# A four-layer block with routed experts: route in three parts, pieces of the norms moved between steps, returned rows added group by group

### What is the reference?

```
x = x + 0.5 * ffn_0(norm(x))      # 8 experts, weights by a "golden zone" of a sigmoid router, all experts computed
x = x + attention_0(norm(x))      # 16 heads, 64 landmarks, iterative inverse
x = x + 0.5 * ffn_0(norm(x))
x = x + 0.5 * ffn_1(norm(x))      # 32 experts, top 4 of each row, and a shared expert
x = x + attention_1(norm(x))      # windows of 128, step 64
x = x + 0.5 * ffn_1(norm(x))

# the routing of ffn_0
inh = sigmoid(x @ Wr / temperature)
in_zone = (inh >= 0.5 - log(4/3)) & (inh <= 0.5)
dist = abs(inh - 1/e)
w = exp(-dist / 0.1) * in_zone
no_expert = sum(w) < 1e-8
fb_w = top-2 of exp(-dist / 0.3), scaled to sum 1
w = where(no_expert, fb_w, w);  w = w / max(sum(w), 1e-8)
```

### What was edited?

The route of ffn_0 is cut in three parts (groups 0; 1; 2 and 3) instead of two (0; 1 to 3), loses three operations, and its pieces are spread over steps 0 to 11. Transposes, copies, powers, splits and the pieces of the sorted layer's routing get other places. The first stage loads two groups of x ahead of the first weights and the other two behind them, runs a Silu on a spare number first, and adds matmuls that nothing reads on TensorE. The returned rows are added group by group, in the next stage's list, with that stage's statistics. The powers of the next groups stand at other places among GpSimd's transfers.

```diff
-        for g in range(NG):
-            SP.dma_start(x[:, 4 * g:4 * g + 4, :], xr[:, 4 * g:4 * g + 4, :]).then_inc(*x_loaded[g].inc)
+        def load_x(g):
+            SP.dma_start(x[:, 4 * g:4 * g + 4, :], xr[:, 4 * g:4 * g + 4, :]).then_inc(*x_loaded[g].inc)
+        load_x(0)
+        load_x(1)
...
+        def keep_warm(n, b):
+            for _ in range(n):
+                PE.matmul(b[:, 0:P], ident[:, :], ident[:, :], start=True, stop=True)
...
-            PARTS = ((0, 1), (1, NG))
+            PARTS = ((0, 1), (1, 2), (2, NG))
...
 # Sorted: at which step of a group each piece stands
-            SOON = dict(variance=0, normalised=1, transposes=1, copy=2, logits=2, split=3, scores=3, top=3, hot=4, counted=4,
-                        exp=4, rank=4, weights=5, rows=5, low=6, count=6, tiles=7, table=8)
-            SPREAD = dict(SOON, top=4, hot=5, counted=5, weights=6, rank=6, rows=7, low=10)
+            SOON = dict(variance=0, normalised=1, transposes=2, copy=3, logits=3, split=4, scores=4, top=4, hot=5, counted=5,
+                        exp=5, rank=5, weights=6, rows=6, low=7, count=7, tiles=8, table=9)
+            SPREAD = dict(SOON, top=5, hot=6, counted=6, rank=6, weights=7, rows=7, low=9)
+            ROUNDS = dict(variance=0, normalised=1, transposes=2, copy=2, logits=3, split=3, scores=3, top=3, hot=4, counted=4,
+                          exp=4, rank=5, weights=5, rows=5, low=6, count=6, tiles=7, table=8)
...
-            def pool_dispatch(self, g, part):
+            def pool_dispatch(self, g, powers_after):
                 POOL.wait_ge(*rows_ready(g + 1))
-                for t in range(4):
-                    POOL.indirect_dma_start(sorted_rows, bass.IndirectOffsetOnAxis(self.row_of[:, g, 4 * part + t:4 * part + t + 1], 0),
-                                            rows_x[:, 4 * g + t, :], None).then_inc(*dispatched.inc)
+                for i in range(4 * TOPK):
+                    if i == powers_after and g < NG - 1:
+                        self.norm.power(g + 1)
+                    POOL.indirect_dma_start(sorted_rows, bass.IndirectOffsetOnAxis(self.row_of[:, g, i:i + 1], 0),
+                                            rows_x[:, 4 * g + i % 4, :], None).then_inc(*dispatched.inc)
...
 # tiles(), at its end: taken out
-                    for g in range(NG):
-                        xg = x[:, 4 * g:4 * g + 4, :]
-                        DVE.wait_ge(*back_loaded[g](1))
-                        DV(DVE.tensor_tensor(xg, back[g][:, :, 0, :], xg, ALU.add))
-                        DV(DVE.tensor_tensor(xg, back[g][:, :, 1, :], xg, ALU.add))
-                        DVE.wait_ge(*pair_added(g + 1))
-                        DVE.tensor_tensor(xg, pair[g], xg, ALU.add).then_inc(*combined.inc)
...
+            def pool_pair(self, g):
+                POOL.wait_ge(*self.back_here[g])
+                POOL.tensor_tensor(self.pair[g], self.back[g][:, :, 2, :], self.back[g][:, :, 3, :], ALU.add).then_inc(*pair_added.inc)
+            def vector_combine(self, g):
...
 # ffn0, GpSimd
-                    for g in range(NG):
-                        for part in range(4):
-                            if (g, part) in ((0, 2), (1, 1), (2, 1)):
-                                srt.norm.power(g + 1)
-                            srt.pool_dispatch(g, part)
+                    for g, transfers in enumerate((6, 4, 3, 0)):
+                        srt.pool_dispatch(g, transfers)
 # ffn0, ScalarE
                 if first:
-                    for i in range(4):
-                        high_part(fresh[i], i)
+                    SCL.activation(primed[:, :], off_center[:, :], ACT.Silu)
                 norm.copy(0)
                 SCL.wait_ge(*norm.ready(0))
                 SCL.copy(x_high[:, 0:GW], xnT[:, 0:GW]).then_inc(*x_high_ready.inc)
+                if first:
+                    high_part(fresh[0], 0)
+                    high_part(fresh[1], 1)
                 FFN0.scalar_route(0)
                 norm.copy(1)
+                if first:
+                    high_part(fresh[2], 2)
+                    high_part(fresh[3], 3)
...
 # ffn0, VectorE
-                later_at = {5: ("read",), 6: ("powers", "zone"), 7: ("best", "two", "weights")}
+                for piece in ("powers", "cubes"):
+                    assert next(routes[0]) == piece
+                routed_at = {0: ((0, "zone"), (0, "best"), (0, "two")), 1: ((0, "weights"),), 2: ((1, "read"),), 3: ((1, "powers"),),
+                             4: ((1, "cubes"), (1, "zone")), 5: ((1, "best"),), 6: ((1, "two"),), 7: ((1, "weights"), (2, "read")),
+                             8: ((2, "powers"), (2, "cubes")), 9: ((2, "zone"),), 10: ((2, "best"), (2, "two")), 11: ((2, "weights"),)}
...
 # ffn0, TensorE
                 if first:
+                    keep_warm(9, bank[5])
+                else:
+                    keep_busy(5, bank[5])
+                norm.transposes(0)
+                keep_warm(2, bank[5])
+                if first:
                     PE.wait_ge(*route_loaded(2))
-                norm.transposes(0)
                 FFN0.logits(0, norm)
                 norm.transposes(1)
+                keep_warm(3, bank[5])
...
-                    if s in (1, 2):
-                        norm.transposes(s + 1)
-                    if 2 <= s < 5:
-                        FFN0.logits(s - 1, norm)
+                    if s in (3, 4):
+                        norm.transposes(s - 1)
+                    if s in (1, 5, 6):
+                        FFN0.logits({1: 1, 5: 2, 6: 3}[s], norm)
...
 # attn1, GpSimd
-                for g in range(NG):
-                    norm.power(g)
+                for g in range(NG + 1):
+                    if g < NG:
+                        earlier.pool_pair(g)
+                    if g > 0:
+                        norm.power(g - 1)
...
                 for b in range(B):
-                    for part in range(4):
-                        if (b, part) in ((0, 1), (1, 0), (1, 3)):
-                            srt.norm.power(b + 1 + (part == 3))
-                        srt.pool_dispatch(b, part)
+                    srt.pool_dispatch(b, 5)
 # attn1, VectorE and TensorE
-                        norm.statistics(g, updated[g])
+                        earlier.vector_combine(g)
+                        norm.statistics(g, earlier.combined[g])
...
+                PE.wait_ge(*earlier.back_here[0])
+                keep_busy(5, bank[5])
```

More of the change, by code:

```diff
@@ L70, in build @@
         zeros = sb("zeros", [P, ROW])
-        off_center = sb("off_center", [P, 1])
+        off_center, primed = sb("off_center", [P, 1]), sb("primed", [P, 1])
         stats = sb("stats", [P, NT, 6])
@@ L264, in logits @@
                 PE.wait_ge(*norm.ready(g))
-                if g:
-                    PE.wait_ge(*route_exp_in(1))
+                if g in (1, 2):
+                    PE.wait_ge(*route_exp_in(g))
                 for t in range(4 * g, 4 * g + 4):
@@ L287, in route @@
                 ids, N = slice(4 * lo, 4 * hi), 4 * (hi - lo)
-                z, inh, w, fb = (r[k][:, ids, 0:8] for k in "abcd")
-                total, has, none = (red[k][:, ids] for k in "abc")
+                z, spot, w, fb = (r[k][:, ids, 0:8] for k in "abcd")
+                total, none = (red[k][:, ids] for k in "ab")
                 def all8(ap2):
@@ L297, in route @@
                 yield "read"
-                DVE.wait_ge(*route_exp_done(3 * n + 1))
-                DV(DVE.tensor_scalar(inh, z, 0.5, 0.5, ALU.mult, ALU.add))
                 DVE.wait_ge(*route_exp_done(3 * n + 3))
-                DVE.tensor_scalar(z, inh, LOWER, None, ALU.is_ge)
                 DV(DVE.tensor_scalar(w, fb, -1.0, 1.0, ALU.mult, ALU.add))
-                DV(DVE.reciprocal(w, w))
+                DVE.reciprocal(w, w)
+                DV(DVE.tensor_scalar(spot, z, 2.0 * LOWER - 1.0, None, ALU.is_ge))
                 DV(DVE.scalar_tensor_tensor(out=fb, in0=fb, scalar=1.0, in1=w, op0=ALU.add, op1=ALU.mult))
-                DVE.scalar_tensor_tensor(out=z, in0=inh, scalar=UPPER, in1=z, op0=ALU.is_le, op1=ALU.mult)
+                yield "powers"
+                DVE.scalar_tensor_tensor(out=z, in0=z, scalar=2.0 * UPPER - 1.0, in1=spot, op0=ALU.is_le, op1=ALU.mult)
                 DV(DVE.tensor_tensor(w, fb, fb, ALU.mult))
                 DV(DVE.tensor_tensor(w, w, fb, ALU.mult))
-                yield "powers"
                 DV(DVE.tensor_tensor(w, w, z, ALU.mult))
+                yield "cubes"
                 DV(DVE.tensor_reduce(out=total, in_=w, axis=AX, op=ALU.add))
                 DVE.tensor_scalar(none, total, 1e-8, None, ALU.is_lt)
-                DVE.tensor_scalar(has, total, 1e-8, None, ALU.is_ge)
                 for t in range(4 * lo, 4 * hi):
@@ L629, in tiles @@
                 back = [home.rearrange("p (t n d) -> p t n d", n=TOPK, d=D)
```

(92 more changed lines are left out.)

10 lines of the change are left out of this document (4 added, 6 removed).

### What does the profiler show before the change?

The page is one execution under the profiler, slowest core; times in us unless marked ns, Lnnn a source line. Parts: engine busy times, 40 slices in busy tenths (PEclk is TensorE's granted clock), DMA queues, the critical chain, the costliest instruction groups (busy, mean ns, idle before and its releaser), DMA issues.

```text
span 994.4 us, 18605 instructions
## 1 busy us (share of the span) xinstructions
PE 741.8 (75%) x6240; PEld 617.9 (62%) x6240; DVE 555.6 (56%) x1694; ACT 425.6 (43%) x1104; POOL 493.3 (50%) x488
## 2 busy tenths in 40 slices
PE   4799988899999797789877777706655795777760
PEld 3678746599777675678766666604555684666650
DVE  5655576578577667777633343336556662434324
ACT  3557546655255354455114555502522221555540
POOL 5545630046460054545744777751144573577773
PEclk9989979999799787998898999957855797999995
DMA  9999999300320220001123343260001112333426
GB/s 244 217 221 218 205 219 216 79 4 4 104 68 1 63 87 1 29 30 45 50 57 91 104 112 110 74 221 1 1 26 32 42 56 78 88 108 109 110 63 221
DMA packets 125757, 94.73 MB, mean 95 GB/s; under 512 B 10496, under 2 KB 116480, under 8 KB 125664
## 3 DMA queue, kind: packets, MB, share of 16 engines
q1 hardware_dynamic: 113472, 71.19, 30.6%
q0 software_dynamic: 10176, 21.65, 6.5%
q10 hardware_dynamic: 2016, 0.69, 0.3%
HBM read 34.12 MB, written 59.38 MB: 94 GB/s over the span
## 4 chain that ended last, share of the span: by engine, by line
PE 50%; DVE 21%; ACT 10%; issue 7%; POOL 7%; DMA 3%; SPq 1%; ACTq 0%; DVEq 0%; POOLq 0%
POOL sorted_rows L436 5%; PE banks L1602 5%; ACT y L700 5%; PE banks L797 4%; PE banks L1081 4%; PE banks L778 4%; DVE t_low L718 3%; PE banks L1631 3%; PE banks L1649 3%; PE banks L779 2%; PE banks L780 2%; ACT t_high L677 2%; PE banks L389 2%; PE banks L390 2%; PE banks L391 2%
## 5 line engine op out<-in xcount | busy, mean ns | idle before, releaser
L666 POOL DMA_INDIRECT expert_rows<-y,goal x190 | 181.9, 957 | 101.5 <-issue 60.8
L436 POOL DMA_INDIRECT sorted_rows<-rows_x,row_of x128 | 126.0, 985 | 78.9 <-DVE row_of L491 42.1
L778 PE MATMUL banks<-routed_high,t_high 128*128 x192 | 59.9, 312 | 64.7 <-DVE t_low L718 64.6
L962 ACT ACTIVATE ys<-banks,wtab 128x128 f32<-128x128 f32 x256 | 73.0, 370 | 72.6 <-PE banks L1081 65.5
L389 PE MATMUL banks<-x_high,w_high 128*128 128x512 f32 x192 | 89.0, 463 | 0.0
L892 POOL TENSOR_TENSOR x<-ys,x 128x512 f32<-128x512 f32 x44 | 56.2, 1278 | 64.1 <-ACT ys L962 63.9
L1081 PE MATMUL banks<-w,hT 128*128 128x128 f32 x512 | 74.6, 292 | 14.6 <-DVE hT L1003 14.6
L778 PEld LDWEIGHTS banks<-routed_high,t_high 128*128 128x128 f32 x192 | 37.1, 193 | 76.2 <-issue 76.2
L1081 PEld LDWEIGHTS banks<-w,hT 128*128 128x128 f32 x512 | 70.0, 204 | 21.1 <-DVE hT L1003 17.8
L735 DVE TENSOR_TENSOR h<-sg,banks 128x512 f32<-128x512 f32 x48 | 33.0, 687 | 87.5 <-ACT sg L684 87.5
L210 PE MATMUL banks<-ident,rows_x 128*128 128x128 f32 x96 | 21.3, 362 | 80.5 <-DVE rows_x L202 48.1
(11 more groups left out here) (295 smaller groups left out, 1944.0 us busy)
## 6 DMA issues: line engine op xcount, KB each, us to landing
sorted_rows<-zeros SPq DMA_DIRECT2D x32, 1120.0 KB, 17.3
tile<-sorted_rows SPq DMA_DIRECT2D x192, 70.0 KB
routed_low<-in_ffn_w SPq DMA_DIRECT2D x8, 512.0 KB, 3.7
w<-in_ffn_w SPq DMA_DIRECT2D x20, 192.0 KB, 5.5
expert_rows<-y,goal POOLq DMA_INDIRECT x190, 2.3
routed_down<-in_ffn_w SPq DMA_DIRECT2D x8, 256.0 KB, 4.8
sorted_rows<-rows_x,row_of POOLq DMA_INDIRECT x128, 2.3
r_home<-expert_rows SPq DMA_DIRECT2D x2, 1024.0 KB, 5.6
```

The costliest lines, as they stand in the source:

```text
L436: POOL.indirect_dma_start(sorted_rows, bass.IndirectOffsetOnAxis(self.row_of[:, g, 4 * part + t:4 * part + t + 1], 0), rows_x[:, 4 * g + t ...
L666: POOL.indirect_dma_start(expert_rows, bass.IndirectOffsetOnAxis(goal[:, 4 * q + i:4 * q + i + 1], 0), y[q % 6][:, i * P:(i + 1) * P], Non ...
L778: PE.matmul(ps, t_high[q % 2][:, rows], routed.high[:, w, :].rearrange("p o c -> p (o c)"), start=True, stop=False)
L962: last = SCL.mul(ys[s % 2][:, j * P:(j + 1) * P], bank[4 + s % 2][:, j * P:(j + 1) * P], wtab[:, t, e:e + 1])
```

### What were the times without the change?

| | |
|---|---|
| median of three runs | 997.11 us (994.73 to 999.42) |
| the profiled execution's own time | 995.74 us |
| span of its profile | 994.4 us |
| mean granted clock of TensorE, of full speed | 0.882 |
| TensorE (PE) busy | 741.8 us (75%) |
| VectorE (DVE) busy | 555.6 us (56%) |
| GpSimd (POOL) busy | 493.3 us (50%) |
| ScalarE (ACT) busy | 425.6 us (43%) |

### Faster or slower?

The kernel now needs 3.6% less time.

The changed kernel takes 961.08 us (median of four runs, 960.47 to 961.75) against 996.87 before (median of four, where the three runs above gave 997.11): ratio 0.964, 95% interval 0.9616 to 0.9665. The span of its profile is 959.3 us in place of 994.4; TensorE's mean granted clock is 0.909 in place of 0.882 of full speed.

What follows compares the result with a forecast made beforehand. The engines wait for one another in turn, so waits were summed: 3.5 + 5 + 4 + 9 + 6 + 5 = 32.5 us off, 30 taken for added small operations and matmuls, giving 967 us, range 951 to 983.

Steps and rivals of the forecast that it cites:

- three terms that were too large: Second hidden product in the first stage, 5 us; hT waits in the third stage, 4; additions before the window attention, 6.
- the 5 us that I forecast for them: Window attention's dispatch: new power places fill GpSimd's 9.80 and 6.19 us idle times; last transfer some 5 us earlier.
- Sorted steps of the second ffn_0: Third stage: later transposes and earlier powers remove nearly all 13.1 us of row waits; last group later, so 9 us.
- The spread of the first route: Second hidden product ahead of most of the route, about 5 us; third stage, 4 of 7.1 us waiting for hT.
- Start: First expert product at about 14 instead of 17.48 us, by less data ahead, early table and copy first: 3.5 us.
- Ahead of attention_1: Before the window attention: returned rows' additions interleaved, VectorE's work the same, TensorE's projections fit inside: 6 us off.
- The way to slower: Both stages with a route: each of three parts holds up hidden products, 28 us more, about 1,002 us; slower 0.05.

### Why the prediction held in its sum, and where its terms were off

The forecast was 967 us (951 to 983), faster; the kernel took 961.08. That the sum came out is in part luck: three terms that were too large (15 us forecast, about 5 measured) stood beside one place where 12 us of the gain had not been seen at all.

**The main cause, left out of the sum: the later round of the transposes in attention_1.** I gave this stretch 5 us, for GpSimd's idle time at powers that stood ahead of ready transfers. It gave 17.1 (131.0 to 113.9 us). Before, TensorE took up the transposes of a batch in the round in which its rows were being normalised, and every score and value product behind them in its list waited too. Over the four batches it stood 15.7 us for normalised rows and 9.6 us for the router's mask; one round later these are 5.0 and 1.9, while the wait for the windows' attention weights (Ew) rose from 4.3 to 14.1. With transposes, logits and rank alone put back one round, the stage took 126.1 us and the kernel 972.92; with the powers alone put back to their old places among the transfers, 116.3 and 963.85. So the later round is worth 12.2 us on top of the powers' new places and 14.7 on top of the old; the powers' places are worth 2.4 us with the later round and 4.9 without it, which is the 5 us that I forecast for them. I had also said that the shared expert's products on TensorE would then set the stage's end, and they do: in the changed kernel the tiles are loaded once the last of these products has ended, at 797.97 us, 5 us behind the last transfer's end, and with the old powers' places they wait for the last transfer. I had seen this very wait in the sorted steps of the second ffn_0, and did not look for it in the same pieces of the next stage. The Trainium skill says so of the queues ("PSUM — Partial Sum Buffer", Engine vs sequencer instructions): matmuls start and complete in program order, and the queues of the other three compute engines are strictly first in, first out. The trace agrees: the work behind a waiting transpose stood still for those 15.7 us.

**Sorted steps of the second ffn_0: right in kind, 9 us forecast, 10.9 measured.** I named the later step of the transposes and the powers behind fewer transfers. Both act, and their gains do not add up: with the routing's old steps alone the stage took 162.4 us, with the powers alone behind the old counts of transfers 165.1, with both 171.6, against 160.1 in the changed kernel. The waits were about half of it. From the kernel before to the changed one TensorE's idle time in this stage fell by 5.0 us, and the same matmuls took 6.0 us less (141.8 to 135.8), at a granted clock of 0.96 instead of 0.88; my sum counted waits alone. What raised the clock was not tried apart. That the last 16 transfers would then set the end came true: the load of the tiles waits for the last of them, where before it waited for the last shared product. That the last group's rows also come a step later was not tried by itself.

**The spread of the first route: 5 us in the first stage and 4 in the second ffn_0 forecast; measured 1.2 and none that can be seen.** The waits for hT over the whole second ffn_0 are 7.1 us before and after. With the steps and transfers put back and the route still in three parts they were 1.2 us, yet that stage took 171.6 us, as long as before (171.0): TensorE waited 6.3 us for the first sorted group's normalised rows instead. The old route with the new steps was not run, so the route's own share stays open. In the first stage the second hidden product came 5.3 us sooner, 0.9 more than the start itself. The failed step: I took a hidden product's own wait for the loss of the stage. New waits stand in its place: VectorE stood 2.71 us for the third group of x, and TensorE's granted clock fell to 0.51 for 7 us behind its pause for the first hidden product. With x loaded ahead of the weights again, the first hidden product came 2.1 us sooner, the clock fell only later and for 3.4 us, and the kernel took 958.13 us, not told apart from 961.08 by the intervals. The 1.2 us are one profile's: with the same code there, these steps took from 90.7 to 93.8 us (before, in its one profile, 94.2).

**Start: 3.5 us forecast, 4.4 measured.** Its first reason fell: with the loads in their old order the first product still came at 13.35 us instead of 13.10. What is left is the table's early load, the copy ahead of the weights' conversion, that conversion in two halves, and the added matmuls; they were not tried apart. In the kernel before TensorE stood 5.10 us for ScalarE's copy of the normalised rows, up to 15.01 us. The added matmuls I had counted as a cost only. Behind them the first expert product took 0.50 us instead of 0.78, and at the start of the second ffn_0, where they stand too, the granted clock was 1.00 (343.36 to 346.40 us), before 0.50 (349.69 to 353.60), so that the first 12 products took 3.0 us instead of 5.0. No run takes them out, so that they are the reason is not shown.

**Ahead of attention_1: 6 us forecast, about 4 measured.** From the first addition to the first projection it took 15.7 us instead of 19.7 (646.79 to 662.52; before 661.91 to 681.64). I thought that the projections would fit between the groups. In the timeline of the changed kernel (first addition, normalisations of groups 0 and 1, transposes of group 1) they do not:

```profile
646.79 0.69 DVE L837 TENSOR_TENSOR x<-xnT,x 128x512 f32<-128x512 f32 x1 [17.07 <-DMA xnT<-expert_rows]
...
654.89 1.11 DVE L210 TENSOR_SCALAR rows_x<-x,mv,rstd 128x128 f32<-128x128 f32 x4
...
660.44 1.11 DVE L210 TENSOR_SCALAR rows_x<-x,mv,rstd 128x128 f32<-128x128 f32 x4
...
661.61 1.12 PE L218 MATMUL banks<-ident,rows_x 128*128 128x128 f32 x4 [4.44 <-DVE rows_x L210]
```

The normalisation of group 1 stands behind the additions of group 2, and TensorE has the transposes of group 1 ahead of the projections of group 0. So the projections begin at 662.52 us, and from there to the first output product all is as before (26.0 us for 26.1). The sorted tiles, up to the load of the returned rows, took 137.6 us for 135.6 in this profile, so the stretch as a whole shows 1.9 us less.

**The way to slower, more waits by three route parts (about 1,002 us), did not come:** over the whole of the two stages the waits for hT were 7.9 and 7.1 us, before 7.5 and 7.1. The sorted tiles and the end, which I left out, took 1.2 us more; between the kernels here, with the same code there, that stretch varies from 156.6 to 159.8.

### What carries over to other kernels?

When a chain of statistics, power, normalisation and transposes runs through four engines, place the transposes so late in TensorE's list that their rows are there: a piece put one round early holds up all that stands behind it, and here one round was worth 12 of 126 us. Once such a wait is found, look for the same helper in the other stages, for each may have it. Where two moves act on the same stage, put back both as well as each: each alone gave 6.5 and 9.2 us, both 11.5. And look at a wait over the whole stage, for it can move: with the route spread and the routing's old steps 7.1 us of waits for hT became 1.2, and 6.3 us of waiting for rows stood in their place.

### What did the runs show of the hardware?

The granted clock fell to 1.2 GHz (0.51 from 20.5 to 27.5 us) after a pause of 3.2 us in TensorE's work that ended at 19.3; in two other profiles of the same code at the start it fell there too, to 0.50 for 6.8 us, behind pauses of 3.1 and 3.3 us. With a pause of 0.8 us there it stayed at 1.00 to 33.2 us and then fell to 0.51 for 3.4 us, behind a pause of 2.75. The kernel before had a pause of 3.0 us up to 27.5 us, and its clock stayed at 1.00 to 50.1 us. So the length of one such pause does not settle whether the clock falls.

An indirect transfer of 128 rows costs GpSimd about 1.26 us (0.96 busy and 0.30 between), so the 64 transfers of a routing with three powers of 1.24 take 64 x 1.26 + 3 x 1.24 = 84 us; the changed attention_1 spends 85.5 us from its first to the end of its last, so GpSimd has next to no idle time between them. Yet they do not set the stage's end there: TensorE's last shared product ends 5 us behind the last transfer.
